# A two-layer gated attention and expert kernel: the zero fill in one transfer behind GpSimd's last keys, and a reordered beginning

## What was changed

The 16 fills of SyncE become one DMA of GpSimd, issued behind its last transfers of keys; the tile of zeros has 128 partitions instead of 41, and GpSimd waits for it to land before the stage's end. In the beginning ScalarE loads the table of its square root first and takes the tanh late; query groups 2 and 3 are projected earlier; group 3's masked queries go to the buffer of xT_hi, which has been read by then, and not into QS behind group 1's transfers. TensorE's wait for the stacks of groups 1 to 3 comes two rounds later, and ScalarE's is gone.

```diff
-        FILL = NBLK * P // B
-        FILL_ROWS = 8
-        zero = sb("zero", [FILL // FILL_ROWS, D], F32)
+        zero = sb("zero", [P, D], F32)
...
+        masked = [QS[:, 0], QS[:, 1], QS[:, 0], k.xT[0][:].rearrange("p t n -> p (t n)").rearrange(
+            "p (i b t h q) -> p i b t h q", i=2, b=GB, t=KD, h=2)]
...
             @block.sync
-                def fill(b):
-                    sp.dma_start(xd[bass.ds(b.b * FILL, FILL), :].rearrange("(p r) d -> p r d", r=FILL_ROWS),
-                                 zero[:].unsqueeze(1).broadcast_to([FILL // FILL_ROWS, FILL_ROWS, D])).then_inc(k.filled, 16)
...
-                    if b is not None:
-                        fill(b)
...
-                sp.wait_ge(zero_set, 1)
                 run(sp, emit)
-                sp.wait_ge(k.filled, 16 * B)
...
             @block.tensor
+                turn_tokens(3)
                 keys(ring(0), 1)
-                turn_tokens(3)
+                queries(2, 0)
+                queries(2, 1)
                 pe.wait_ge(w_lo, 3)
                 vals(ring(0), 0)
-                queries(2, 0)
-                queries(2, 1)
-                vals(ring(0), 1)
                 queries(3, 0)
                 queries(3, 1)
+                vals(ring(0), 1)
...
             @block.scalar
-                act.wait_ge(g_in, 32)
-                nc.scalar.activation(k.tg_x[:], k.g_x[:], ACT.Tanh).then_inc(tanh_done, 1)
-                nc.scalar.activation(k.tg_f[:], k.g_f[:], ACT.Tanh).then_inc(tanh_done, 1)
+                act.wait_ge(eps_set, 1)
+                nc.scalar.activation(warm[:], eps[:], ACT.Sqrt).then_inc(warmed, 1)
                 high(0)
                 deviation(0)
-                high(1)
                 deviation(1)
                 x_high(0)
+                high(1)
...
-                x_high(3)
-                cast(ring(1))
+                queries(2)
                 act.wait_ge(v_ones, 1)
                 project(ring(0), 2)
-                queries(2)
+                cast(ring(1))
+                queries(3)
                 project(ring(0), 3)
+                act.wait_ge(g_in, 32)
+                nc.scalar.activation(k.tg_x[:], k.g_x[:], ACT.Tanh).then_inc(tanh_done, 1)
+                nc.scalar.activation(k.tg_f[:], k.g_f[:], ACT.Tanh).then_inc(tanh_done, 1)
...
             @block.gpsimd
                 stack_queries(pool, 3)
                 run(pool, emit)
+                pool.dma_start(xd.rearrange("(n p) d -> p n d", p=P),
+                               zero[:].unsqueeze(1).broadcast_to([P, NBLK, D])).then_inc(k.filled, 16)
+                pool.wait_ge(k.filled, 16)
```

More of the change, by code:

```diff
@@ L129, in l0_attention @@
         root = sb("root", [T, B], F32)
-        eps = sb("eps", [T, 1], F32)
+        eps, warm = sb("eps", [T, 1], F32), sb("warm", [T, 1], F32)
         stkQ = sb("stkQ", [98, B, KD, JJ, QW], BF16)
@@ L169, in l0_attention @@
         (g_in, b_in, bo_in, id_zero, id_done, eps_set, tanh_done, pair_sum, pair_done, st_done, var_done, root_done,
-         rstd_done, xn_done, x_full, x_hi, x_lo, w_hi, w_lo, wo_scaled, bo_scaled, q_full, q_copied, q_hi, q_lo) = (
+         rstd_done, xn_done, x_full, x_hi, x_lo, w_hi, w_lo, wo_scaled, bo_scaled, q_full, q_copied, q_hi, q_lo, warmed) = (
             sem(s) for s in ("gin", "bin", "boin", "idzero", "iddone", "epsset", "tanh", "pairsum", "pair", "stats", "var",
                              "root", "rstd", "xn", "xfull", "xhi", "xlo", "whi", "wlo", "woscaled", "boscaled", "qfull",
-                             "qcopied", "qhi", "qlo"))
+                             "qcopied", "qhi", "qlo", "warmed"))
         rows = lambda g: slice(GB * g, GB * (g + 1))
@@ L212, in stack_queries @@
                     eng.dma_start(stkQ[32 * i:32 * i + 32, rows(g), :, jj, :],
-                                  QS[32 * jj:32 * jj + 32, g % QN, part].rearrange("p b t h q -> p b t (h q)"))\
+                                  masked[g][32 * jj:32 * jj + 32, part].rearrange("p b t h q -> p b t (h q)"))\
                         .then_inc(q_in[g], 16)
@@ L387, in emit @@
                 def emit(p, b, n, w, x, l):
-                    if n is not None and isinstance(n.b, int) and n.b == 2:
-                        for g in range(1, NG):
-                            pe.wait_ge(q_in[g], 3 * JJ * 16)
                     for s in range(NJ):
@@ L411, in emit @@
                             values(row, g)
+                    if n is not None and isinstance(n.b, int) and n.b == GB - 1:
+                        for g in range(1, NG):
+                            pe.wait_ge(q_in[g], 3 * JJ * 16)
                 run(pe, emit)
@@ L455, in queries, with copied @@
                         act.wait_ge(pair_done, 1)
-                    for m in range(KD):
+                    if g == QN:
+                        act.wait_ge(q_in[0], 3 * JJ * 16)
+                    def copied(m):
                         n = KD * g + m
@@ L460, in queries, with masks @@
                         nc.scalar.activation(qf[:, m], queried(n), ACT.Identity, bias=bias[:, 0, m:m + 1]).then_inc(q_copied, 1)
-                        act.wait_ge(q_copied, n + 1)
-                        if g >= QN:
-                            act.wait_ge(q_in[g - QN], 3 * JJ * 16)
+                    def masks(m):
+                        act.wait_ge(q_copied, KD * g + m + 1)
                         for h in range(2):
-                            nc.scalar.activation(QS[:, g % QN, 0, :, m, h, :], qf[:, m].rearrange("p (b q) -> p b q", q=T), ACT.Copy,
+                            nc.scalar.activation(masked[g][:, 0, :, m, h, :], qf[:, m].rearrange("p (b q) -> p b q", q=T), ACT.Copy,
                                                  scale=pair[:, h:h + 1]).then_inc(q_hi, 1)
+                    copied(0)
+                    if g == NG - 1:
+                        copied(1)
+                        masks(0)
+                    else:
+                        masks(0)
+                        copied(1)
+                    masks(1)
                 act.dma_start(raw[:, 0], a["L0_Wq"].rearrange("(t p) n -> p t n", p=P)).then_inc(wl_in[0], 16)
@@ L475, in _ @@
                 act.dma_start(bo_b[:], a["L0_bo"].partition_broadcast(T)).then_inc(bo_in, 16)
-                act.wait_ge(g_in, 32)
-                nc.scalar.activation(k.tg_x[:], k.g_x[:], ACT.Tanh).then_inc(tanh_done, 1)
-                nc.scalar.activation(k.tg_f[:], k.g_f[:], ACT.Tanh).then_inc(tanh_done, 1)
+                act.wait_ge(eps_set, 1)
+                nc.scalar.activation(warm[:], eps[:], ACT.Sqrt).then_inc(warmed, 1)
                 high(0)
                 deviation(0)
-                high(1)
                 deviation(1)
                 x_high(0)
+                high(1)
                 cast(ring(0))
-                high(2)
                 deviation(2)
                 x_high(1)
+                high(2)
                 queries(0)
@@ L492, in _ @@
                 queries(1)
+                x_high(3)
                 project(ring(0), 1)
-                x_high(3)
-                cast(ring(1))
+                queries(2)
                 act.wait_ge(v_ones, 1)
                 project(ring(0), 2)
-                queries(2)
+                cast(ring(1))
+                queries(3)
                 project(ring(0), 3)
+                act.wait_ge(g_in, 32)
+                nc.scalar.activation(k.tg_x[:], k.g_x[:], ACT.Tanh).then_inc(tanh_done, 1)
+                nc.scalar.activation(k.tg_f[:], k.g_f[:], ACT.Tanh).then_inc(tanh_done, 1)
                 act.wait_ge(wl_in[3], 16)
@@ L506, in _ @@
                 nc.scalar.activation(bo_b[:], bo_b[:], ACT.Copy, scale=k.tg_x[:T, 0:1]).then_inc(bo_scaled, 1)
-                queries(3)
                 def emit(p, b, n, w, x, l):
@@ L512, in emit @@
                         act.wait_ge(q_lo, KD * NG * 2)
-                        for g in range(NG):
-                            act.wait_ge(q_in[g], 3 * JJ * 16)
                     for s in range(NJ):
@@ L588, in queries @@
                 def queries(g):
-                    if g >= QN:
-                        dve.wait_ge(q_in[g - QN], 3 * JJ * 16)
+                    if g == QN:
+                        dve.wait_ge(q_in[0], 3 * JJ * 16)
                     for m in range(KD):
@@ L593, in queries @@
                             dve.wait_ge(q_hi, 2 * (KD * g + m) + h + 1)
-                            nc.vector.scalar_tensor_tensor(QS[:, g % QN, 1, :, m, h, :], qf[:, m].rearrange("p (b q) -> p b q", q=T),
-                                                           pair[:, h:h + 1], QS[:, g % QN, 0, :, m, h, :],
+                            nc.vector.scalar_tensor_tensor(masked[g][:, 1, :, m, h, :], qf[:, m].rearrange("p (b q) -> p b q", q=T),
+                                                           pair[:, h:h + 1], masked[g][:, 0, :, m, h, :],
                                                            ALU.mult, ALU.subtract).then_inc(q_lo, 1)
```

(2 more changed lines are left out.)

## The program it belongs to

```python
x = x + tanh(g_xattn[0]) * L0_xattn(layernorm(x), ctx, ...)
x = x + tanh(g_ffn[0]) * L0_ffn(layernorm(x), ...)
...
def L0_xattn(tgt, src):
    q, k, v = (tgt @ Wq + bq), (src @ Wk + bk), (src @ Wv + bv)   # 16 heads of 16
    weights = softmax(q @ k.T / sqrt(16))
    return (weights @ v) @ Wo + bo
def L0_ffn(x):                        # per token: two of 14 experts, and two shared
    gates = top2(softmax(x @ router_w)), normalised
    return sum(gates * expert(x)) + sum(shared(x))
```

## Baseline

| | |
|---|---|
| median of 3 runs | 1190.42 us (1189.7 to 1190.51) |
| profiled execution, its span | 1191.97 us, 1190.3 us |
| PE busy | 901.3 us (76%) |
| DVE busy | 655.3 us (55%) |
| ACT busy | 523.7 us (44%) |
| POOL busy | 342.9 us (29%) |
| first attention, up to the first matmul of its output projection | 384.3 us |

### Profiler output for the unedited kernel

One profiled execution on the slowest core, in us unless ns is written; L12 is line 12 of the kernel. 1 busy time (PEld: TensorE's weight loads), 2 busy tenths in 40 slices (PEclk: granted clock), 3 DMA queues, 4 the chain that ended last, 5 costly groups with the idle time before them and its releaser, 6 DMA issues. The chain is left out here.

```text
span 1190.3 us, 23522 instructions
## 1 busy us (share of the span) xinstructions
PE 901.3 (76%) x7667; PEld 710.5 (60%) x7667; DVE 655.3 (55%) x1537; ACT 523.7 (44%) x1089; POOL 342.9 (29%) x355
## 2 busy tenths in 40 slices
PE   4687877887866578459999997477785798989970
PEld 2355655555645468459877775367773566666650
DVE  7655545555452878556433332375863555555548
ACT  4544534444443166322333322255663566666650
POOL 3723131313110025780000000576661222222220
PEclk9678988989796758769999999698897899999995
DMA  6932222222210235540122221487410000000002
GB/s 144 202 70 71 65 67 66 63 68 60 61 41 23 65 114 177 178 151 27 46 63 68 68 64 54 129 213 205 118 56 1 0 0 1 0 1 0 0 1 62
DMA packets 79577, 85.19 MB, mean 72 GB/s; under 512 B 17622, under 2 KB 70022, under 8 KB 79494
## 3 DMA queue, kind: packets, MB, share of 16 engines
q1 hardware_dynamic: 69158, 67.55, 20.1%
q0 software_dynamic: 7296, 14.71, 5.0%
q10 hardware_dynamic: 3040, 1.81, 0.6%
HBM read 52.90 MB, written 16.25 MB: 58 GB/s over the span
## 5 line engine op out<-in xcount | busy, mean ns | idle before, releaser
L633 DVE TENSOR_REDUCE a_mx<-ps 112x2 f32<-112x750 f32 x128 | 119.7, 935 | 53.4 <-PE ps L331 49.9
L525 ACT ACTIVATE a_Pf<-ps 125x672 f32<-125x672 f32 x128 | 91.2, 729 | 68.5 <-PE ps L279 67.6
L1970 POOL TENSOR_TENSOR f_rl<-f_rf,f_rh 128x448 bf16<-128x448 f32 x64 | 66.2, 1035 | 186.6 <-DVE f_rh L1998 186.6
L51 PE MATMUL ps<-f_w2hi,f_hh 128*128 (+1 forms) x292 | 84.9, 291 | 39.1 <-DVE f_hl L1325 39.1
L279 PE MATMUL ps<-a_stkQ,a_stkK 98*125 98x224 bf16 (+1 forms) x384 | 67.4, 290 | 49.9 <-DMA a_stkQ<-a_cneg 49.9
L1478 POOL DMA_INDIRECT a_yg<-f_yd,pos x32 | 33.5, 1048 | 213.5 <-POOLq L88 205.1
L1323 DVE CAST f_hh<-f_hf 128x512 bf16<-128x512 f32 (+1 forms) x57 | 32.6, 571 | 109.5 <-ACT f_hf L1181 85.4
L1951 ACT ACTIVATE f_rf<-ps,f_ln 128x112 f32<-128x112 f32 x256 | 91.7, 436 | 1.3 <-PE ps L1927 1.3
L279 PEld LDWEIGHTS ps<-a_stkQ,a_stkK 98*125 98x125 bf16 x384 | 52.0, 155 | 61.2 <-issue 31.1
L331 PE MATMUL ps<-a_stkK,a_stkQ 96*112 96x375 bf16 x256 | 76.4, 385 | 15.8 <-ACT a_qf L460 5.3
L51 PE MATMUL ps<-f_w2hi,f_rh 128*112 128x256 bf16 x256 | 73.2, 286 | 19.4 <-POOL f_rl L1970 19.4
(11 more groups left out here) (359 smaller groups left out, 2622.8 us busy)
## 6 DMA issues: line engine op xcount, KB each, us to landing
f_raw<-F_w SPq DMA_DIRECT2D x28, 512.0 KB, 4.1
a_ctxF<-ctxT SPq DMA_DIRECT2D x16, 375.0 KB, 5.5
a_cT<-ctxT SPq DMA_DIRECT2D x16, 375.0 KB, 6.1
a_cR<-ctx SPq DMA_DIRECT2D x16, 375.0 KB
f_xd<-a_zero SPq DMA_DIRECT2D x16, 328.0 KB
f_xg<-f_xd SPq DMA_DIRECT2D x41, 128.0 KB, 2.2
f_yd<-f_yo SPq DMA_DIRECT2D x41, 128.0 KB, 1.7
a_stkK<-a_KS SPq DMA_DIRECT2D x96, 46.9 KB, 3.1
```

Source lines behind the costliest of these rows:

```text
L51: ins = nc.tensor.matmul(out, l, r, start=first and i == 0, stop=last and i == len(steps) - 1)
L525: nc.scalar.activation(Pf[:, s % PB], psST[:C, s % 2, :SC, :QW], ACT.Exp).then_inc(exp_done, 1)
L633: nc.vector.reduce_max(mx[:, n.odd, 2 * j:2 * j + 2], psMX[:T, :, :S], AX).then_inc(mx_red, 1)
L1970: nc.gpsimd.tensor_tensor(rl[:, t.odd], rf[:, t.odd], rh[:, t.odd], ALU.subtract).then_inc(r_lo, 1)
```

## Measured

Run time went down by 6.2%.

The changed kernel takes 1117.13 us (median of 4 runs, 1113.8 to 1118.65) against 1190.47 us: a ratio of 0.938, 95% interval 0.936 to 0.940. The profiled execution takes 1118.65 us, its span is 1116.9 us, 73.4 us shorter than before.

What follows compares the result with a forecast made beforehand. TensorE was taken to bound the first attention's rounds, waiting for maxima behind zero fills in SyncE's queue. Gains of 49.9 + 5 + 4 + 10 - 5 = 64 us gave 1126 us, range 1108 to 1146.

Steps and rivals of the forecast that it cites:

- The main cause: First attention's rounds: TensorE waits for negated maxima behind a zero fill in SyncE's queue; all 49.9 us should go.
- Leaving SyncE's queue: First attention's rounds: with no fill ahead, the maxima land some 2 us after 210.6, ahead of their reader.
- The term for the clock: TensorE's matmuls just after each wait: they run slowly there, and 10 us were put on that.
- The term for the beginning: Start of the kernel: a table load of 1.28 us leaves the path, group 3 waits for no buffer; about 4 us together.
- The idle before the output projection: TensorE after the last values: idle of 6.0 us shrinks to about 1, if the merged fill is over; 5 us counted.
- The crowding of the last maxima by the large transfer: Last two rounds: the large fill crowds the maxima; 5 us taken off the gain.
- The way to a slower kernel: End of the stage: merged transfer at the old fills' rate holds it some 200 us longer, 1390 us; chance of slower 0.03.

## Review

### Why the prediction was right, and where its terms were off

**The main cause was named rightly.** The prediction said that in the rounds of the first attention TensorE is bound by the second half of the negated maxima, which stands in SyncE's queue behind a zero fill of 328 KB that takes about 16 us, and that this wait of 49.9 us would go. It fell to 2.4 us, a round from 19.8 to 15.0 us, and the kernel from 1190.47 to 1117.13 us. With the fills merged and moved to GpSimd, and the old beginning kept, the kernel took 1115.92 us; with the fills put back into the changed kernel it took 1193.33 us. The fill is the whole gain. Leaving SyncE's queue, the step that the prediction counted on, is only part of that, though: with the same slow fills issued from ScalarE's queue the kernel took 1158.95 us in a single run, a gain of 31 us instead of 74. Waits of 14.5 us for maxima were left, and TensorE's waits for the pieces of the keys rose from 3.2 to 21.1 us.

**Why the fill was slow was left open, and that is the deeper cause.** The prediction treated the 16 us of a fill as given and counted on the move out of the queue. With the fills left at the same place of SyncE's queue, but of 80 partitions instead of 41, the kernel took 1109.26 us in a single run; with 82 partitions, 1114.89 us. A fill ran at 26 GB/s with 41 partitions, at 48 with 82; from first to last packet it took 14.1 and 7.6 us, and 1.5 with 80. The Trainium skill, "DMA: Bandwidth & Descriptors", section "Why a DMA increments its semaphore by 16 and not by 1", says that a transfer is spread over the largest number of engines, at most 16, that divides the slowest dimension of both sides. For 41, 82 and 80 partitions that gives 1, 2 and 16, and the traces agree for the first two: DMA shares of 0.08 and 0.14 of 16 engines. A placement of maxima is eight pieces: with fills of 41 partitions ahead of it one of the eight passed only behind the fill's last packet, the other seven 1.7 us and more ahead of it. So moving the fill was one way to mend it, and changing its shape was enough.

**The term for the clock was mis-sized.** The prediction gave 10 us for matmuls that run slowly just after each wait. TensorE's busy time for the same work, from the context of row 2, early in the rounds, to the output projection, fell by 20.2 us (241.8 to 221.5). Of it 17.4 us are in the rounds, with the granted clock going from 0.90 to 0.99, that is to nearly all of the time at 2.4 GHz instead of a mix of 2.4 and 1.2. The 10.2 us above the term are more than the 9 us by which the kernel was faster than the 1126 us forecast.

**The term for the beginning failed.** Forecast were 4 us from an earlier table load and a freed buffer. A lead is visible, 3.7 us where GpSimd makes the low part of row 2's context, but it does not last: against the kernel with only the fill changed, which has the old beginning, it is 4.3 us at row 2 (70.33 against 74.62), 1.5 us at row 14 (250.72 against 252.18) and 0.5 us at the output projection (309.28 against 309.75). The round after row 2 took 15.6 us with the new beginning, for 173 matmuls at a granted clock of 0.91, and 13.0 us with the old one, for 160 at 1.00. So the mark came at an earlier point of TensorE's work, and the clock, at 0.50 from 65 to 71 us, had not risen yet; why was not tried. The beginning alone made the kernel 0.3% slower (interval 0.1 to 0.6).

**Of the smaller terms one held, and one came out near by another way.** The idle before the output projection fell from 6.0 to 0.8 us, 5.2 where 5 were forecast. The crowding of the last maxima by the large transfer was put at 5 us; against a single run with fills of 80 partitions, the fill merged on GpSimd makes that stretch 5.6 us longer. It does hold up the maxima, in one wait of 2.3 us, but TensorE's idle time in the stretch is not longer (8.9 against 9.2 us). The cost is slower matmuls: the granted clock stands at 0.50 from 286 to 302 us, from that wait on, and TensorE is busy for 48.7 us instead of 42.7. That the size fits is in part luck. The way to a slower kernel, a merged transfer as slow as 16 old fills, did not happen: the merged fill of 128 partitions landed 19.9 us after its issue, 16.5 us ahead of the output projection. That this is a matter of its shape is argued from SyncE's fills; a merged fill of 41 partitions was not tried.

The gain by place: 51.1 us of idle time and 20.2 us of clock from row 2 to the output projection, 3.7 us ahead of row 2, less 1.6 us in the stages behind, 73.4 us of span. The crowding is within the clock's part.

### What to carry to other kernels

Before a slow transfer is moved off a queue, ask why it is slow: compare its GB/s with its neighbours' and its DMA share with one sixteenth, and look at the count of partitions. Here 41 partitions, a prime count, kept 328 KB on about one engine for 16 us, where 320 KB on 80 partitions landed in 3.2 us. When a wait's releaser is a tiny transfer, look at its issue: up to 6.79 us where 0.76 is the median pointed here to a slow transfer ahead in the same queue. A short issue does not clear the slow transfer: from another queue it left issues of at most 1.37 us, and 35.6 us of waits for maxima and keys.

### What was not expected of the hardware

- The waits of 3.6 us a round cost more than their own length: with them the granted clock was 0.90 in the rounds, without them 0.99, and TensorE's busy time there fell by 17.4 us.
- Another queue did not free the maxima fully: with the slow fills on ScalarE's queue 14.5 us of waits for maxima were left, and 21.1 us of waits for keys came.
- GpSimd's fill of 5.38 MB took 1,328 packets on the software queue, where SyncE's fills had taken 5,264 on the hardware one. While it ran, from 272.9 to 292.8 us, the DMA engines were busy 0.87 of the time at 284 GB/s, and TensorE's granted clock was 0.80; in the same window of the kernel with fills of 80 partitions it was 1.00 (the two single rows below). The clock did not fall with the transfer's start but at a wait of 2.37 us for the maxima that ended at 285.79, and it stayed at 0.50 after the transfer had landed (the last rows, of the changed kernel).

```profile
272.90:292.80 19.90, 15.45 (x166) 10.76 (x168) 11.83 (x24) 8.12 (x15) 2.13 (x1) 0.80 0.87 284
```

```profile
272.90:292.80 19.90, 15.57 (x217) 10.72 (x216) 13.55 (x29) 10.90 (x21) 1.50 (x3) 1.00 0.25 58
```

```profile
285.79 0.82 PE L271 MATMUL ps<-a_stkQ,a_stkK 98*125 98x224 bf16 x3 [2.37 <-DMA a_stkQ<-a_cneg]
...
278.00:282.00 4.00, 3.35 (x49) 2.41 (x51) 2.89 (x7) 1.82 (x4) 0.00 (x0) 1.00 1.01 336
286.00:290.00 4.00, 4.00 (x36) 3.03 (x36) 1.34 (x3) 1.72 (x3) 0.00 (x0) 0.50 1.02 347
294.00:298.00 4.00, 2.97 (x32) 2.21 (x32) 0.93 (x4) 1.63 (x3) 0.00 (x0) 0.50 0.01 3
```
